# The stage in front of five attention units: folded weights, one score pass with queries on partitions, router and experts with queries on partitions

## The chip, the cores and the metric

The kernel runs on one Trainium2 chip, on 8 cores that each compute one sample of a batch of 8 and exchange nothing. The metric is the device time of the slowest core in microseconds (us).

## What is computed

Each sample has x (256 rows of 128), a context of 1601 rows of 128, one condition vector of 128 and a mask over the context. Four layers run one after the other. The change touches the first, which reads (cut):

```
nx = layer_norm(x, gamma, beta)
q, k, v = nx @ Wq, ctx @ Wk, ctx @ Wv
weights = softmax(q @ k.T / sqrt(128))              # over 1601 keys, one head
evidence = weights @ v
combined = concat(nx, evidence, cond)               # cond the same in each row
router_probs = softmax(combined @ router_W + router_b)        # 3 experts
h = silu(combined @ e_w1 + e_b1)                    # 3 x 256 wide
routed = sum_e router_probs[e] * (h[e] @ e_w2[e] + e_b2[e])
g = sigmoid(silu(combined @ gate_w1 + gate_b1) @ gate_w2 + gate_b2)
x = x + g * (routed @ out_w + out_b)
```

The other three hold five attentions of 16 heads of 8 (units 0 to 4: 0 and 2 over x itself, 1, 3 and 4 over the context, 3 with the mask) and two MLPs. Unit 1 projects its keys from layernorm(ctx), unit 3 from ctx, unit 4 from a layernorm of ctx with scale and shift.

## The kernel before, in words

Everything lives in SBUF. `plan()` writes one list of steps, STEPS, in TensorE's order; each engine walks that list and does its part of every step, so the list fixes the order on all engines. The stage in front of the units is written out by hand at the head of `plan()`; behind it a greedy planner picks the next step by the costs in COST and by when banks and inputs are free. It starts from the numbers in `busy` and `end`. Some context work (`ctx_values`, `ctx_ratio`, `ctx_keys`, `ctx_split` of units 3 and 4) is slotted in as extras with due times.

The front stage before: load the context in rows; transpose it on TensorE (L893) into ctxT; transpose the normed x; project keys (`proto_keys`, L902, key features on partitions) and values (`proto_values`, L910); project the query; one score pass with queries on partitions only to find each query's maximum (`proto_max`, L938, reduced by VectorE); a second score pass with keys on partitions (`proto_scores`, L876), in which a two-row product adds the negated maximum; exp on ScalarE; `proto_sums` (L1015) sums values by probabilities, with VectorE adding up the weights for the denominator and four products with ones spreading it (L1013). Then `sequence_columns` (L960) makes 18 products of a weight block with one condition column; the router's logits are computed with each router column spread by GpSimd to a 128-wide block (L801), so that every one of 128 partitions holds them (L1034, L1040); the experts' hidden layer follows (L1025), then the gate, the product of hidden and router probabilities on VectorE (L1554), `proto_mix` (L1063, L1066) and `proto_out`. VectorE adds to x and norms it for unit 0, one half of the 256 rows after the other (L1441 to L694).

Between these stand context steps for unit 1: GpSimd norms ctx_rows in place (L807); TensorE turns it again (`ctx_turn` "L1", L893); `ctx_keys` 1 projects it (L902); ScalarE reads the product out twice (L1241); `ctx_split` on GpSimd splits it into three bf16 parts (L840 to L842). SyncE's queue stores the parts to an image in DRAM (L740), waits for all six stores, and loads them back as k_stack (L763), which unit 1's score maxima need (`max`, L1128, reduced by VectorE at L1588). The step `ctx_ratio` (L832) later rescales the normed rows for unit 4.

Unit 0 begins with `turn` of block 1 (L918, read out into xT at L1269), then q, k, v (L1091), a split of q and k into bf16 parts (L1614 to L1616), stacks (L876), maxima (`self_max`, L1137, L1594), negated maxima (L1490 to L1492), scores, exp, values.

## Time and profile before

| | |
|---|---|
| median of 3 runs | 550.02 us (547.21 to 550.14) |
| the profiled execution's own time | 548.25 us |
| its span, core 4 (the slowest) | 546.4 us |
| spans of the 8 cores | 529.6 to 546.4 us |
| busy share of the span: TensorE, VectorE, ScalarE, GpSimd | 86%, 60%, 56%, 16% |
| chain that ended last: TensorE, ScalarE, VectorE, issue, DMA | 66%, 15%, 12%, 5%, 2% |
| TensorE instructions | 3490 |
| HBM read, written | 20.27 MB, 9.20 MB |

The span runs from the first to the last instruction of a core; the device time is 1.85 us longer than it in this execution. Busy shares are means over stages with different limits, so the stage in front must be read by itself: it covers roughly the first sixth of the span. The granted clock is a share of 2.4 GHz: 1.00 is 2.4 GHz, 0.50 is 1.2 GHz, and a value between is a mean of both over the stretch.

### The profile page before, as it was taken

The numbers are of one execution on the slowest core, as the hardware profiler recorded it, in microseconds if no ns is written. First come the engines' busy times: TensorE is split into PE (matmuls) and PEld (weight loads), VectorE is DVE, ScalarE is ACT, GpSimd is POOL, SyncE is SP. The second block draws the span as 40 slices with busy tenths as digits, with TensorE's granted clock in tenths as the row PEclk, the third lists the DMA queues.
The fourth block names the chain that finished last, engine by engine and source line by source line (L and its number), as shares of the span: only waits on it lengthen the run. The fifth ranks groups of instructions, "written<-read, shape, count | busy, mean of one in ns | idle before, by whom it ended". The sixth has DMA issues, their size and how long they took to land.

```text
span 546.4 us, 9675 instructions; the slowest of 8 cores (529.6 to 546.4 us)
## 1 busy us (share of the span) xinstructions
PE 468.8 (86%) x3490; PEld 258.6 (47%) x3490; DVE 325.2 (60%) x825; ACT 307.0 (56%) x428; POOL 87.5 (16%) x143
## 2 busy tenths in 40 slices
PE   1999797779889999997857878999998899899986
PEld 1548575636434434553545442344445445444433
DVE  4453557774786657660224579786765587668810
ACT  1331515475416576777454952476776567756684
POOL 6553005560000023220000000000622002200000
PEclk9998766766757888998876978699999899989998
DMA  7961004470000024700000000000363000000000
GB/s 203 324 189 49 1 4 91 96 237 1 0 1 2 0 57 126 241 2 1 1 1 2 1 0 1 2 1 1 111 192 121 1 1 1 1 1 2 6 1 6
DMA packets 10190, 28.45 MB, mean 52 GB/s; under 512 B 975, under 2 KB 3600, under 8 KB 9634
## 3 DMA queue, kind: packets, MB, share of 16 engines
q1 hardware_dynamic: 10146, 27.83, 17.9%
q8 instruction: 31, 0.51, 0.4%
q14 instruction: 13, 0.11, 0.1%
HBM read 20.27 MB, written 9.20 MB: 54 GB/s over the span
## 4 chain that ended last, share of the span: by engine, by line
PE 66%; ACT 15%; DVE 12%; issue 5%; DMA 2%; SPq 0%; ACTq 0%
PE ob L1172 15%; PE st L1152 14%; PE ring L1128 12%; PE st L876 6%; DVE chunk_max L1588 6%; ACT probs L1383 5%; PE st L910 3%; ACT q_stack L1376 3%; PE st L902 2%; PE ring L876 2%; DMA ctx_rows<-in_ctx 2%; PE ring L1184 1%; PE ob L1015 1%; PE st L893 1%; DVE chunk_max L1594 1%
## 5 line engine op out<-in xcount | busy, mean ns | idle before, releaser
L1588 DVE TENSOR_REDUCE chunk_max<-ring 128x1 f32<-128x401 f32 (+1 forms) x384 | 198.4, 568 | 75.2 <-PE ring L1128 72.8
L1383 ACT ACTIVATE probs<-st 128x1024 f32<-128x1024 f32 x172 | 174.8, 1024 | 77.9 <-PE st L1152 75.9
L1128 PE MATMUL ring<-k_stack,q_stack 128*128 128x401 bf16 (+1 forms) x384 | 115.3, 368 | 14.1 <-ACT q_stack L1376 5.9
L1172 PE MATMUL ob<-probs,v_ones 128*32 128x256 f32 (+1 forms) x1376 | 115.0, 407 | 10.1 <-ACT probs L1383 9.6
L1152 PE MATMUL st<-q_stack,k_stack 128*128 128x256 bf16 (+1 forms) x624 | 99.8, 287 | 1.9 <-ACT q_stack L1376 1.9
L1152 PEld LDWEIGHTS st<-q_stack,k_stack 128*128 128x128 bf16 (+1 forms) x624 | 61.4, 103 | 38.7 <-issue 18.0
L1128 PEld LDWEIGHTS ring<-k_stack,q_stack 128*128 128x128 bf16 x384 | 32.9, 101 | 87.7 <-issue 82.6
L840 POOL TENSOR_TENSOR kf<-kf,k_parts 128x401 f32<-128x401 f32 (+1 forms) x12 | 11.4, 954 | 271.3 <-ACT k_parts L1241 271.3
L1172 PEld LDWEIGHTS ob<-probs,v_ones 128*32 128x32 f32 (+1 forms) x1376 | 27.5, 109 | 52.1 <-ACT probs L1383 29.0
L1376 ACT ACTIVATE q_stack<-ring 8x512 bf16<-8x512 bf16 x40 | 23.6, 589 | 33.7 <-PE ring L1143 33.1
L876 PE MATMUL st<-parts,const_bits 128*128 128x128 bf16 x336 | 28.1, 257 | 4.6 <-DVE parts L1616 4.0
L1621 DVE RECIPROCAL den_inv<-ring 128x16 f32<-128x16 f32 x10 | 2.6, 256 | 47.3 <-PE ring L1184 47.3
L876 PEld LDWEIGHTS st<-parts,const_bits 128*128 128x128 bf16 x336 | 25.8, 118 | 7.7 <-DVE parts L1616 6.0
L1594 DVE TENSOR_REDUCE chunk_max<-ring 128x2 f32<-128x512 f32 x32 | 20.5, 685 | 9.8 <-PE ring L1137 9.8
L1359 ACT ACTIVATE q_stack<-st 64x512 bf16<-64x512 f32 x32 | 18.9, 591 | 6.8 <-PE st L876 6.5
L854 POOL TENSOR_SCALAR root<-rstd,root 128x1 f32<-128x1 f32 x18 | 6.1, 341 | 82.9 <-DVE rstd L1437 81.7
L1249 ACT ACTIVATE v_ones<-st 128x1024 f32<-128x1024 f32 (+1 forms) x8 | 6.5, 811 | 22.4 <-PE st L910 22.3
L893 PE MATMUL st<-const,ctx_rows 128*128 128x128 f32 (+1 forms) x39 | 7.6, 368 | 11.8 <-DMA ctx_rows<-in_ctx 11.8
L1137 PE MATMUL ring<-self_stack,q_stack 128*128 128x256 bf16 x64 | 12.8, 305 | 3.3 <-DVE chunk_max L1594 3.0
L910 PE MATMUL st<-main_weights,ctxT 128*128 128x128 f32 (+1 forms) x78 | 14.6, 366 | 0.0
L910 PEld LDWEIGHTS st<-main_weights,ctxT 128*128 128x128 f32 (+1 forms) x78 | 14.0, 275 | 0.5 <-issue 0.4
L1632 DVE TENSOR_TENSOR x<-x,ring 128x128 f32<-128x128 f32 x12 | 3.4, 285 | 17.7 <-PE ring L876 11.1
(189 smaller groups left out, 512.2 us busy)
## 6 DMA issues: line engine op xcount, KB each, us to landing
k_stack<-stack_image SPq DMA_DIRECT2D x6, 1601.0 KB, 10.6
stack_image<-k_parts SPq DMA_DIRECT2D x18, 400.2 KB, 6.1
main_weights<-in_weights_main SPq DMA_DIRECT2D x1, 2304.0 KB, 22.0
stack_image<-in_fixed_rows SPq DMA_DIRECT2D x8, 200.1 KB
const_bits<-in_const_bits SPq DMA_DIRECT2D x1, 1536.0 KB, 26.3
k_stack<-in_weights_proto SPq DMA_DIRECT2D x1, 1408.0 KB, 15.8
k_stack<-in_weights_sequence SPq DMA_DIRECT2D x1, 1284.5 KB, 12.5
ctx_rows<-in_ctx SPq DMA_DIRECT2D x1, 768.0 KB
```

The source lines that it names most:

```text
L876: ins = pe.matmul(dst, lhs, rhs, start=(n == 0), stop=(n == len(pairs) - 1), skip_group_check=True)
L893: ins = pe.transpose(buf[:, at:at + r], ctx_rows[0:r, t, :], ident[0:r, 0:r])
L910: ins = pe.matmul(buf[0:r, at:at + D], src[:, 128 * t:128 * t + r], weight, start=True, stop=True, skip_group_check=True)
L1128: pe.matmul(free_bank(step)[:, 0:n], q_stack[:, pair, par, half(s)], stack(u)[:, pair, c * MXW:c * MXW + n], start=True, stop=True).then_i ...
L1137: ins = pe.matmul(buf[:, par * T:(par + 1) * T], q_stack[:, pair, par, half(s)], stack(u)[:, pair, 0:T], start=True, stop=True, skip_group ...
L1152: ins = pe.matmul(buf[0:r, k * 2 * QH:(k + 1) * 2 * QH], stack(u)[:, BP * b + i, t * 128:t * 128 + r], q_stack[:, BP * b + i, :, half(s)], ...
L1172: ins = pe.matmul(ob[32 * k:32 * (k + 1), (at % 2) * T:(at % 2 + 1) * T], vx[VALUES_OF[u]][0:r, t, 2 * pair:2 * (pair + 1), :].rearrange(" ...
L1359: ins = act.activation(q_stack[at, pairs, par, half(s)], buf[at], ACT.Copy)
L1376: ins = act.activation(q_stack[at, BP * b:BP * (b + 1), par, half(s)], buf[at, 0:QH].unsqueeze(1).to_broadcast([MAXROWS, BP, QH]), ACT.Copy)
L1383: act.activation(p, buf, ACT.Exp, scale=SCALE8).then_inc(st_read, 1)
L1588: dve.tensor_reduce(chunk_max[:, i, par, c:c + 1], buf[:, 0:min(MXW, NC - c * MXW)], AX.X, ALU.max).then_inc(ring_read["dve"], 1)
L1594: dve.tensor_reduce(chunk_max[:, i, :, 0], buf.rearrange("p (s n) -> p s n", s=2), AX.X, ALU.max).then_inc(ring_read["dve"], 1)
```

## The change

What it does, part by part:

- The host hands in the context both transposed (`ctxT`) and in rows padded by tiles, and Wk, Wq and e_w2 transposed. The first order of the loads is x, const, mask, the first weights, ctxT in four pieces, columns, ctx_rows, proto weights, sequence weights. The 13 raw transposes of the context are gone.
- Wq and Wk are folded into one block (`proto_fold`), so the scores are (nx @ folded) @ ctx.T and `proto_keys` is gone. Values are summed over raw context rows, and Wv is applied once to the sum (`proto_ev`), so `proto_values` is gone.
- One score pass with queries on partitions (`proto_max`, 512 columns at a time) fills four banks for each half; VectorE takes maxima, ScalarE does one exp of 128x1601 with the running sum as output (`proto_exp`). The probabilities are then transposed by TensorE (`proto_turn`, 26 transposes), read out half by ScalarE, half by VectorE, and `proto_sums` runs over ctx_rows. The denominators are spread by one product with a diagonal (`proto_share`).
- e_w2 and out_w are folded (`proto_second`, six products), and out_w's part of the biases (`proto_row`); router logits have queries on partitions (eight products 3 wide); the experts' first half (`proto_begun`) is put ahead of the evidence; hidden times second weights goes straight to rows (`proto_mid`, `proto_out`), where the router's probabilities are one number per partition. GpSimd's nine spread blocks become one (`cond_spread`).
- The gate is a tanh in place of a sigmoid; ScalarE loads tables ahead of use by one-column activations (`set_wanted`).
- VectorE norms both halves together (`norm_both`), for block 0 and for block 1.
- Context statistics are cut into pieces; GpSimd norms into a second place (`ctx_norm`, lent from k_parts) after the router; `ctx_turn` "L1", `ctx_keys` 1 and `ctx_split` 1 leave the front stage and follow `add_bias` in the planner's side list, which puts them among unit 0's first maxima. `ctx_ratio_` norms the raw rows anew, with two operations per element in place of one.

```diff
@@ -122,48 +126,52 @@
...
-    for c in range(TURNS_OF_CTX):
-        add(("ctx_turn", "raw", c))
+    add(("proto_fold",))
...
-    for c in range(TURNS_OF_CTX):
-        add(("proto_keys", c))
...
-        for c in range(CHUNKS):
+        for c in range(WAYS):
             add(("proto_max", s, c))
-    for c in range(TURNS_OF_CTX):
-        add(("proto_values", c))
-    add(("proto_neg",))
-    add(("ctx_stats",))
-    add(("proto_scores", 0))
+        add(("proto_neg", s))
+        add(("proto_exp", s))
+    add(("ctx_stats", 0))
+    add(("proto_turn", 0))
+    add(("proto_turn", 1))
     for c in range(PROTO_TURNS):
-        if c + 1 < PROTO_TURNS:
-            add(("proto_scores", c + 1))
+        if c == 1:
+            add(("proto_share",))
+            add(("mask",))
+        if c == 3:
+            add(("proto_second",))
+            add(("proto_row",))
         add(("proto_sums", c))
+        if c + 1 < STATS:
+            add(("ctx_stats", c + 1))
+        if c + 2 < PROTO_TURNS:
+            add(("proto_turn", c + 2))
+    add(("ctx_aggr",))
     add(("proto_take",))
+    add(("proto_begun", 0))
+    add(("proto_ev",))
+    add(("proto_begun", 1))
...
     for s in range(HALVES):
-        add(("proto_gate", s))
-    for c in range(TURNS_OF_CTX):
-        add(("ctx_turn", "L1", c))
-    add(("proto_mix",))
-    add(("mask",))
+        add(("proto_mid", s))
     for s in range(HALVES):
         add(("proto_out", s))
-    for c in range(TURNS_OF_CTX):
-        add(("ctx_keys", 1, c))
-    for c in range(CHUNKS):
-        add(("ctx_split", 1, c))
-    busy = {"PE": 3.5, "DVE": 6.9, "ACT": 7.8, "POOL": 0.0}
...
-    end["k_loaded", 1] = 12.0 + LOAD
+    add(("proto_gate",))
+    for s in range(HALVES):
+        add(("proto_add", s))
+    add(("proto_norm",))
+    busy = {"PE": 0.0, "DVE": 5.5, "ACT": 0.0, "POOL": 8.0}
...
     biases_ = [("gates",), *(("biases", c) for c in range(len(PRODUCTS_IN_BIAS))), ("add_bias",)]
+    biases_ += [("ctx_turn", "L1", c) for c in range(TURNS_OF_CTX)] + [("ctx_keys", 1, c) for c in range(TURNS_OF_CTX)]
+    biases_ += [("ctx_split", 1, c) for c in range(CHUNKS)]
...
-        if biases_ and ("query", 0, HALVES - 1) in end:
+        if biases_ and ("self_keys", 0, HALVES - 1) in end:
             consider(0.5, biases_[0], "biases")
...
+            sp.dma_start(mask_in, A["mask"]).then_inc(mask_loaded, 16)
+            sp.dma_start(weights["first"], A["weights_first"]).then_inc(weights_loaded["first"], 16)
+            for c in range(WAYS):
+                at = slice(c * BANK, min((c + 1) * BANK, NC))
+                sp.dma_start(ctxT[0][:, at], A["ctxT"][:, at]).then_inc(ctxT_loaded[c], 16)
             sp.dma_start(columns[:], A["columns"]).then_inc(columns_loaded, 16)
-            sp.dma_start(weights["first"], A["weights_first"]).then_inc(weights_loaded["first"], 16)
-            for group in ("sequence", "proto"):
+            sp.dma_start(ctx_rows[:].rearrange("p t d -> p (t d)"), A["ctx_rows"]).then_inc(ctx_loaded, 16)
+            for group in ("proto", "sequence"):
                 sp.dma_start(weights[group], A["weights_" + group]).then_inc(weights_loaded[group], 16)
-            sp.dma_start(mask_in, A["mask"]).then_inc(mask_loaded, 16)
...
+            def ctx_root(step):
+                pool.wait_ge(ctx_loaded, 16)
                 pool.wait_ge(stats_ready, 1)
                 for t in range(CT):
                     r = rows_in(t)
-                    ins = pool.tensor_scalar(ctx_rows[0:r, t, :], ctx_rows[0:r, t, :], ctx_mv[0:r, t, 0:1],
+                    ins = pool.tensor_scalar(ctx_norm[0:r, t, :], ctx_rows[0:r, t, :], ctx_mv[0:r, t, 0:1],
                                              ctx_rstd[0:r, 0, t:t + 1], ALU.subtract, ALU.mult)
...
-                turn_is_full(pool, last_of("ctx_turn", "L1"))
+                pool.wait_ge(values_done, PROTO_TURNS)
                 pool.wait_ge(stats_ready, 1)
                 for t in range(CT):
                     r = rows_in(t)
-                    ins = pool.tensor_scalar(ctx_rows[0:r, t, :], ctx_rows[0:r, t, :], ctx_ratio[0:r, t:t + 1], None, ALU.mult)
+                    ins = pool.tensor_scalar(ctx_rows[0:r, t, :], ctx_rows[0:r, t, :], ctx_mv[0:r, t, 0:1],
+                                             ctx_rstd[0:r, 1, t:t + 1], ALU.subtract, ALU.mult)
...
             def proto_max(step):
                 _, s, c = step
                 ring_is_read(pe, ("proto_query",))
-                turn_is_read(pe, last_of("proto_keys"))
-                n = min(MXW, NC - c * MXW)
-                pe.matmul(free_bank(step)[:, 0:n], qf0[:, half(s)], kf[:, c * MXW:c * MXW + n], start=True,
+                pe.wait_ge(ctxT_loaded[c], 16)
+                at = slice(c * BANK, min((c + 1) * BANK, NC))
+                pe.matmul(wide0[s][:, at], qk[:, half(s)], ctxT[0][:, at], start=True, stop=True).then_inc(s0_full, 1)
...
+            def proto_turn(step):
+                c = step[1]
+                buf = free_turn(step)
+                for s in range(HALVES):
+                    pe.wait_ge(p0_ready, s + 1)
+                    for t in range(4 * c, min(4 * c + 4, CT)):
+                        r, at = rows_in(t), (t - 4 * c) * T + s * QH
+                        ins = pe.transpose(buf[0:r, at:at + QH], p0[:, s, 128 * t:128 * t + r], ident)
+                ins.then_inc(st_full, 1)
...
+            def second_of(s, n, buf):
+                hidden_there(n)
+                return pe.matmul(buf[:, (n // 2) * D:(n // 2 + 1) * D], hT[:, n, half(s)], second[:, n, :], start=False,
+                                 stop=(n % 2 == 1), skip_group_check=True)
+            def proto_mid(step):
+                s = step[1]
+                ring_is_read(pe, ("proto_row",))
+                turn_is_read(pe, ("proto_second",))
+                buf = free_bank(("proto_out", s))
+                pe.matmul(buf[:, 0:E * D], ones[0:1, :], second_row[:].rearrange("p e n -> p (e n)"), start=True, stop=False,
+                          skip_group_check=True)
+                for n in range(4):
+                    second_of(s, n, buf)
+            def proto_out(step):
+                s = step[1]
+                for n in range(4, 2 * E):
+                    ins = second_of(s, n, bank(step))
+                ins.then_inc(ring_full, 1)
...
+            def proto_exp(step):
+                s = step[1]
+                act.wait_ge(neg0_ready, s + 1)
+                act.activation(p0[:, s, :], wide0[s][:, 0:NC], ACT.Exp, scale=SCALE128, bias=neg0[:, s, 1:2],
+                               accum_out=share[:, s, 0:1]).then_inc(p0_ready, 1)
...
+            def norm_both(e):
+                for s in range(HALVES):
+                    ins = dve.bn_stats(pair_stat[:, s, :], x[:, s, :])
+                link(ins)
+                for s in range(HALVES):
+                    ins = dve.bn_aggr(mv[:, s, :], pair_stat[:, s, :])
+                link(ins)
+                v, minus_half, a = pair_root[:, 0, :], pair_root[:, 1, :], pair_root[:, 2, :]
+                link(newton(rstd[:], inverse_root_guess(rstd[:], [mv[:, :, 1]], [NORM_EPS[e]], v, minus_half, a),
+                            minus_half, a))
+                for s in range(HALVES):
+                    end_norm(dve, e, s)
...
+            def proto_add(step):
+                s = step[1]
+                ring_is_read(dve, ("proto_out", s))
+                ring_is_read(dve, ("proto_gate",))
+                link(dve.scalar_tensor_tensor(routed[:, s, :], gate_rows[:, s, :], 1.0, routed[:, s, :], ALU.add, ALU.mult))
+                tick(dve.scalar_tensor_tensor(x[:, s, :], routed[:, s, :], 0.5, x[:, s, :], ALU.mult, ALU.add))

```

How the list moves instructions. First TensorE at the end of the stage, before: the last products of the stage, unit 1's keys (st<-ctxT,main_weights), the two transposes of the normed x, and unit 0's first products.

```order
L876 MATMUL ring<-k_stack,k_parts 128x128 [waits ring_read_act]
L876 MATMUL ring<-k_stack,ones 128x128
L876 MATMUL ring<-k_stack,k_parts 128x128 [waits ring_read_act]
L876 MATMUL ring<-k_stack,ones 128x128
L902 MATMUL st<-ctxT,main_weights 128x512 [waits st_read,weights_main_loaded]
L902 MATMUL st<-ctxT,main_weights 128x512
L902 MATMUL st<-ctxT,main_weights 128x512 [waits st_read,weights_main_loaded]
L902 MATMUL st<-ctxT,main_weights 128x65
L918 MATMUL ring<-const,xn 128x128 [waits ring_read_act,xn_ready0]
L918 MATMUL ring<-const,xn 128x128 [waits ring_read_dve,xn_ready1]
L1091 MATMUL ring<-xT,main_weights 128x128 [waits ring_read_dve,ring_read_act]
L1091 MATMUL ring<-xT,main_weights 128x128 [waits ring_read_act]
```

The same place now (k_stack,hT is the gate's product; banks is the tensor that holds the ring):

```order
L1092 MATMUL banks<-second,hT 128x128 [waits hidden_ready] x4
L1117 MATMUL banks<-k_stack,hT 128x128 [waits ring_read_dve,st_read]
L1119 MATMUL banks<-k_stack,ones 128x128
L1117 MATMUL banks<-k_stack,hT 128x128
L1119 MATMUL banks<-k_stack,ones 128x128
L944 MATMUL banks<-const,xn 128x128 [waits ring_read_dve,xn_ready0,weights_main_loaded]
L944 MATMUL banks<-const,xn 128x128 [waits ring_read_dve,xn_ready1,weights_main_loaded]
L1138 MATMUL banks<-xT,main_weights 128x128 [waits ring_read_act] x2
L1138 MATMUL banks<-main_weights,xT 128x128 [waits ring_read_act]
L1138 MATMUL banks<-xT,main_weights 128x128 [waits ring_read_act] x2
L903 MATMUL st<-parts,const_bits 128x128 [waits st_read,const_loaded,parts_ready]
```

The four products of `ctx_keys` 1 have gone from between the stage and unit 0, as have the transposes of `ctx_turn` "L1" earlier in it.

TensorE in unit 0's first maxima now (banks<-self_stack,q_stack are the maxima, k_parts the normed context rows, st<-ctxT,main_weights the keys):

```order
L1184 MATMUL banks<-self_stack,q_stack 128x256
L917 MATMUL st<-const,k_parts 128x128 [waits st_read,ctx_normed]
L917 MATMUL st<-const,k_parts 128x128 x7
L1184 MATMUL banks<-self_stack,q_stack 128x256 [waits st_read,ring_read_dve]
L1184 MATMUL banks<-self_stack,q_stack 128x256
L1184 MATMUL banks<-self_stack,q_stack 128x256 [waits st_read,ring_read_dve]
L1184 MATMUL banks<-self_stack,q_stack 128x256
L1184 MATMUL banks<-self_stack,q_stack 128x256 [waits st_read,ring_read_dve]
L1184 MATMUL banks<-self_stack,q_stack 128x256
L917 MATMUL st<-const,k_parts 128x128 [waits st_read,ctx_normed]
L917 MATMUL st<-const,k_parts 128x128 x3
L917 MATMUL st<-const,k_parts 128x65
```

The keys' four products follow three maxima further on. Before, nothing stood between these maxima: thirteen transposes and four products have moved in.

GpSimd's order around unit 1's keys, before:

```order
L807 TENSOR_SCALAR ctx_rows<-ctx_rows,ctx_mv,ctx_rstd 128x128 [waits stats_ready,st_full]
L807 TENSOR_SCALAR ctx_rows<-ctx_rows,ctx_mv,ctx_rstd 128x128 x11
L807 TENSOR_SCALAR ctx_rows<-ctx_rows,ctx_mv,ctx_rstd 65x128
L840 TENSOR_TENSOR kf<-kf,k_parts 128x401 [waits st_read]
L841 CAST k_parts<-kf 128x401 [waits pool_step]
L842 TENSOR_TENSOR k_parts<-kf,k_parts 128x401 [waits pool_step]
```

and now:

```order
L833 TENSOR_SCALAR k_parts<-ctx_rows,ctx_mv,ctx_rstd 128x128 [waits stats_ready,ctx_loaded]
L833 TENSOR_SCALAR k_parts<-ctx_rows,ctx_mv,ctx_rstd 128x128 x11
L833 TENSOR_SCALAR k_parts<-ctx_rows,ctx_mv,ctx_rstd 65x128
L841 TENSOR_TENSOR main_weights<-main_weights,gates 128x128 [waits biases_ready]
L843 TENSOR_TENSOR main_weights<-main_weights,gates 128x128 x4
L847 TENSOR_TENSOR x<-x,biases 128x128 [waits xn_ready0]
L847 TENSOR_TENSOR x<-x,biases 128x128 [waits xn_ready1]
L850 MEMSET v_ones 128x3328 [waits values_done]
L867 TENSOR_TENSOR kf<-kf,k_parts 128x401 [waits st_read]
L868 CAST k_parts<-kf 128x401 [waits pool_step]
L869 TENSOR_TENSOR k_parts<-kf,k_parts 128x401 [waits pool_step]
```

Before, the split (kf, k_parts) came ahead of the work on main_weights and x; now it comes behind it, and behind a memset of v_ones.

## Rows read from the trace of the kernel before

**Rows 1.** Spans and mean granted TensorE clock of each die (core 4 is on die 1)
```profile
die 0 (median of its cores): 532.4 us, clock 0.908
die 1 (median of its cores): 543.9 us, clock 0.865
```

**Rows 2.** Busy time by stretch, core 4: PE, PEld, DVE, ACT, POOL, clock, DMA share, GB/s
```profile
12.00:47.00 35.00, 33.19 (x140) 21.19 (x139) 16.09 (x59) 11.07 (x17) 20.49 (x28) 1.00 0.78 234
47.00:64.00 17.00, 16.53 (x77) 14.32 (x75) 5.43 (x12) 3.09 (x5) 0.00 (x0) 0.76 0.01 3
...
88.00:104.00 16.00, 14.72 (x133) 13.78 (x134) 10.84 (x21) 9.54 (x26) 9.32 (x12) 0.68 0.69 146
104.00:140.00 36.00, 28.68 (x198) 17.01 (x195) 23.66 (x67) 20.19 (x32) 13.29 (x21) 0.66 0.33 97
```

**Rows 3.** Instructions in order of time, core 4: the landmarks of the sum
```profile
11.84 0.20 ACT L1235 ACTIVATE silu_cond<-columns 128x1 f32<-128x1 f32 x1 [9.84 <-DMA columns<-in_columns]
87.47 0.83 ACT L1269 ACTIVATE xT<-ring,seq_cols 128x128 f32<-128x128 f32 x2
103.71 0.96 PE L1137 MATMUL ring<-self_stack,q_stack 128*128 128x256 bf16 x6
139.95 0.78 PE L1128 MATMUL ring<-k_stack,q_stack 128*128 128x401 bf16 x3 [0.27 <-issue]
159.25 0.27 PE L1143 MATMUL ring<-const_bits,neg_cols 128*128 128x128 bf16 x1 [0.64 <-DVE chunk_max L1588]
```

**Rows 4.** Instructions in order of time, core 0: its first product
```profile
14.47 2.90 PE L893 MATMUL st<-const,ctx_rows 128*128 128x128 f32 x13 [14.47 <-DMA ctx_rows<-in_ctx]
```

**Rows 5.** Instructions in order of time, core 4: TensorE's and ScalarE's prices
```profile
11.77 2.90 PE L893 MATMUL st<-const,ctx_rows 128*128 128x128 f32 x13 [11.77 <-DMA ctx_rows<-in_ctx]
15.46 2.98 PE L902 MATMUL st<-ctxT,k_stack 128*128 128x512 f32 x8 [0.36 <-ACT ctxT L1241]
24.96 3.06 PE L910 MATMUL st<-k_stack,ctxT 128*128 128x128 f32 x26
40.92 1.99 PE L1015 MATMUL ob<-probs,v_ones 128*128 128x256 f32 x8
41.03 1.02 ACT L1296 ACTIVATE probs<-st 128x1024 f32<-128x1024 f32 x1 [4.06 <-PE st L876]
49.04 3.10 PE L960 MATMUL ring<-silu_cond,k_stack 128*128 128x1 f32 x16
58.56 1.89 PE L1025 MATMUL st<-k_parts,k_stack 128*128 128x256 f32 x8
62.96 1.28 ACT L1311 ACT_TABLE_LOAD   x1
96.60 1.25 PE L876 MATMUL ring<-main_weights,spread_cols 128*128 128x128 f32 x6
```

**Rows 6.** In order of time, core 4: VectorE in one norm (first, last), a stall, eight maxima
```profile
80.30 0.29 DVE L1441 BATCH_NORM_STATS2 stat<-x 128x6 f32<-128x128 f32 x1
82.81 0.35 DVE L694 TENSOR_SCALAR xn<-x,mv,rstd 128x128 f32<-128x128 f32 x1
106.97 3.22 DVE L1491 CAST neg_cols<-neg_max 128x8 bf16<-128x8 f32 x1
146.33 3.94 DVE L1588 TENSOR_REDUCE chunk_max<-ring 128x1 f32<-128x401 f32 x8 [0.61 <-PE ring L1128]
```

**Rows 7.** The DMA queue, and landing by line (KB, us): unit 1's keys
```profile
87.62 13.08 SPq L740 DMA_DIRECT2D stack_image<-k_parts  x6
107.89 0.94 SPq L763 DMA_DIRECT2D k_stack<-stack_image  x2
...
k_stack<-stack_image SPq DMA_DIRECT2D x6, 1601.0 KB, 10.6
```

**Rows 8.** Two lines by source (min/median/max ns): VectorE's split, GpSimd's rows
```profile
L1614 DVE TENSOR_TENSOR whole<-whole,parts x14: 279/292/1030, 89.2 to 473.2; 128x128 f32<-128x128 f32 x14
L807 POOL TENSOR_SCALAR ctx_rows<-ctx_rows,ctx_mv,ctx_rstd x13: 783/792/1412, 33.4 to 44.2; 128x128 f32<-128x128 f32 x12, 65x128 f32<-65x128 f32 x1
```

More of the change, by code:

```diff
@@ L365, in plan @@
             biases_.pop(0)
[L366 removed]
+            while biases_ and COST[biases_[0][0]][0] is None:
                 emit(biases_.pop(0))
@@ L1027, in by_experts, with proto_begun @@
                 return ins
+            def proto_begun(step):
+                c = step[1]
+                by_experts(free_turn(("proto_experts", c)), c, 0, xT[:])
             def proto_logits(step):
-                pe.wait_ge(router_ready, 1)
-                buf = free_turn(step)
-                for e in range(E):
-                    pe.matmul(buf[:, e * T:(e + 1) * T], router[:, 0, e, :], xT[:], start=(e % 2 == 0), stop=False,
-                              skip_group_check=True)
-                pe.wait_ge(weights_loaded["proto"], 16)
@@ L1037, in proto_logits @@
-                by_experts(free_turn(("proto_experts", 0)), 0, 0, xT[:])
-                pe.wait_ge(ev_ready, 1)
-                for e in range(E):
-                    ins = pe.matmul(buf[:, e * T:(e + 1) * T], router[:, 1, e, :], evT, start=False, stop=True,
-                                    skip_group_check=True)
-                ins.then_inc(st_full, 1)
+                ring_is_read(pe, ("proto_ev",))
+                pe.wait_ge(spread_ready, 1)
+                buf, of = free_bank(step), w("L0_xcond_router_W")
```

493 lines of the change are left out of this document (253 added, 240 removed).

## The prediction

> **What bounds it now.** I read the cores first. The profiled core 4 is on the slower die, whose clock is lower [rows 1]; I work on core 4 throughout, since the slowest core is the metric. Next the stretches: TensorE is busy 33.19 of 35 us from 12 to 47, 16.53 of 17 after that, and 28.68 of 36 in unit 0 [rows 2]. So TensorE's own work bounds the front stage until 64 us. From there dependent steps on VectorE and ScalarE leave it idle in turns. The landmarks [rows 3]: columns land at 11.84; the second half of xT for unit 0 is out at 88.30 (87.47 + 0.83); unit 0's first maximum starts at 103.71 (call that point S), unit 1's first at 139.95, and the negated maxima of unit 1's first batch are turned at 159.25. Behind that the work is the same before and after.
>
> The sum is made against the profiled execution (548.25 us, span 546.4), 1.8 us under the median of the runs shown.
>
> **The front stage anew, step by step.** Prices from [rows 5] unless said.
>
> 1. Start. 1.26 MB lie ahead of `columns` and in it, against 1.09 MB, in larger rows; I take its landing at 11.0. No row shows the new queue. From above it is bounded by core 0, where the first product waited for the context until 14.47 [rows 4]; from below by the bytes alone, 1.26 MB at the 234 GB/s of the stretch after 12 [rows 2], which from 2 us on is 7.4. This core's 11.84 is nearest. Transposes of the context (2.90), keys (2.98) and values (3.06) go.
> 2. ScalarE: silu 0.2, a table load 1.28, one column 0.2, `folded` 0.3, xT twice 0.4: 2.8, to 13.8. TensorE's query product and its copy (0.38): 1.1, to 14.9.
> 3. `proto_max`: 2 x 2.98, to 20.9; last maximum and two small steps 0.7; exp of 1601 columns. One of 1024 takes 1.02, so 1.6: 23.2. The first half's exp is hidden by the second half's products.
> 4. 22 of the 26 transposes remain at 2.90/13 = 0.223: 4.9. `proto_sums`, 13 tiles at 1.99 for 4: 6.5. `proto_share` 0.5. Seconds and row, 12 products 128 wide at 3.06/13 = 0.235: 2.8, plus 0.8 for the small ones' loads. Sum 15.5, to 38.7. The copies (0.6 each on ScalarE and VectorE) hide under the next transposes; without that cover each of four would cost 0.6. Before, both passes and sums ended at 47.
> 5. `proto_begun` 0 and 1, `proto_ev`: 8 products of 256 at 1.89/4 = 0.47: 3.8. `sequence_columns`: 15 products in place of 18; eight of them took 3.10, 0.39 each, and 0.235 is the price at full clock, so 3.5 to 5.8; I take 4.7. Logits, 8 tiny products that still load 128x128 of fp32: 1.9. `proto_experts`, 7 of 256: 3.5. Sum 13.9, to 52.6.
> 6. `proto_mid`, `proto_out`, `proto_gate`: 16 products 128 wide and two of 384. At 0.235 that is 5.2; at 1.25/3 = 0.42, the price of late rows, 8.4. I take 7.5, since this place shows the lower clock today: 60.1. ScalarE's silus of their inputs run one piece ahead.
> 7. Tanh 0.4, four adds 1.3, then `norm_both`. One norm takes from 80.30 to 83.16, 2.9 [rows 6]; both together have two more wide steps, three more small ones and two more aggregates: 4.3. Turn and xT 1.2. Sum 7.2, to 67.3.
> 8. GpSimd norms the context behind the router, from about 51: 13 instructions at 0.79 to 1.41 [rows 8], so until 62 to 66, across VectorE's adds and norm. A VectorE instruction with both inputs in SBUF took 0.292 as a rule and 1.03 beside GpSimd's split [rows 8]. Four adds and part of the norm meet the last of them: 1.5, from 0 to 5. xT: 68.8 in place of 88.3, so **19.5 saved** (15 to 24 with the landing and the clock).
>
> The memsets of GpSimd start only with `columns`, so the first norm no longer waits for one; it ends long before xT needs it and is costed at nothing. The gain hangs on step 2 instead.
>
> **From xT to S.** Before 15.4 us. The split of unit 1's keys no longer runs beside VectorE's splits of q and k, which took up to 1.03 instead of 0.29 [rows 8]; but TensorE was busy 14.72 of 16 us there [rows 2], so only the first wait goes: **2.4 saved** (0 to 5). S comes at 81.8.
>
> **Unit 0, and the wait that comes in.** Before, S to unit 1's first maximum was 36.2 us. Now 13 transposes and 1601 key columns stand in it: 2.90 + 2.98 at full clock [rows 5], half as long again at 0.66, and 4 to 5 us of ScalarE's reads. A stall goes: a cast stood 3.22 us behind a memset of GpSimd [rows 6], while now the cast comes later in it. By itself this path would take some 37 to 38.
>
> The keys of unit 1 take longer. Before, their chain began at 87.62, in front of unit 0 [rows 7]: stores, the wait for them, the loads issued at 107.89, landing 10.6 later, at 118.5. That was 30.9 us from the last read of the keys, and 21.5 us ahead of their use. Now the keys are read out at about S + 14: three maxima, the first transposes, three maxima, the rest, three maxima, the products, two pairs of reads. So they are there at S + 44.9. It becomes the wait that ends last: 44.9 instead of 36.2, **8.7 given back** (4 to 13). SyncE's queue has nothing else to do there, but behind this wait stand all of unit 1's maxima, and `ctx_ratio_` on GpSimd follows the split, so that it meets both norms for unit 1; the wait for the keys covers that.
>
> **Unit 1's first batch.** Before, its 32 maxima and what stood between took 19.3 us, because the other half's transposition, query and stacks were done in the middle. Now these are done during the wait, and maxima run at 3.94/8 = 0.49 [rows 6]: 15.8. With a later product moved ahead: **4.0 saved** (0 to 5).
>
> Sum: -19.5 - 2.4 + 8.7 - 4.0 = -17.2. 548.25 - 17.2 = 531.0 in the profiled execution; against the median, 550.0 - 17.2 = 532.8. I say **532.5**. About 0.5% (2.75 us) is what a measurement of this kernel can tell from no change.
>
> **Rivals.**
> - *GpSimd blocks VectorE for good.* Each dependent step of `norm_both` waits for a GpSimd instruction in flight, and in unit 0 the thirteen of `ctx_ratio_`, each 0.8 to 1.4, alternate with the two norms for unit 1. For it: 0.292 against 1.03 [rows 8]. Against it: most steps are tiny, and at unit 0 the key wait covers them. Price: step 8 at 5 (+3.5), and unit 0's own path at 37.5 + 13 x 0.9 = 49, 4.3 past the keys: 532.5 + 7.8 = **540**. Chance 0.2. The Trainium skill, SBUF — State Buffer, Who interferes with whom, says just this: an instruction of VectorE with two SBUF inputs and one of GpSimd that reads SBUF exclude each other for the whole of it.
> - *The keys arrive in time.* ScalarE reads them at S + 11, the stores drain 3 us faster, and full clock saves 4 in the front: first maximum at S + 39, so -6 - 4: **522.5**. For it: the clock is 1.00 until 47 [rows 2]. Against it: 0.66 in unit 0. Chance 0.16.
> - *The front doesn't shrink*, because the loads now bound it: xT waits for the main weights, last but one in the queue. They would have to land after 84 us, and today the DMA share is 0.01 from 47 on [rows 2]. Chance 0.02, at **549.5**.
> - *Slower.* The new stage has more short steps with TensorE idle between them, and TensorE falls to its lower level (0.50, 1.2 GHz) and stays. Price: 45 us of its work at a mean of 0.85 become 76, less 6 hidden: +25; unit 0's 43 at 0.67 [rows 2] become 58: +14. 532.5 + 39 = **571**. It decides from +17.5, about half of that. Against it: no stretch is under 0.66 today [rows 2]. Chance 0.02.
>
> **How the numbers follow.** The forecast has 0.60, with 525 to 540 as its own range. The range takes in the blocked case and most of the early one: **521 to 543**. Faster by over 0.5%: 0.60 + 0.2 + 0.16 = 0.96, less 0.01 for mixtures: 0.95. Same 0.03, slower 0.02.
>
> **What the profile should show.** `columns` near 11; xT out at 65 to 72; TensorE's work until the last sum ending near 39, the experts near 53; unit 0's first maximum at 78 to 85; keys' first store about 14 behind it, loads 20 behind the store, and unit 1's first maximum right at their landing, some 45 behind S, with a wait for DMA in front of it. Steps wrong would show as: a store later than S + 17; adds and norm stretched to 0.9 a step; a granted clock of 0.5 in the front. The forecast falls if xT comes after 76, or if the keys land 20 us before use or 20 after.

## The result

The changed kernel took 521.61 us (median of 4 runs, 521.11 to 523.08) against 550.08 for the kernel before (4 runs, 547.21 to 551.72): ratio 0.9473, 95% interval 0.9432 to 0.9514. The profiled execution took 523.08 us with a span of 521.2, 25.2 under the one of before. In some executions one die runs at a lower clock and the whole takes some per cent longer, as in the profile of before, where die 1 was 11.5 us behind die 0 [rows 1], and from here on medians and ratios are of the executions without such a gap. Both kernels were run again: so taken, the kernel before has 538.4 us (11 executions, 536.35 to 539.41), the changed kernel 522.24 (4, 521.90 to 522.71), ratio 0.9692 (0.9664 to 0.9721), which is 15 to 18 us less. So the change is worth 16.6 us (538.4 x 0.0308), and the first comparison, with 28.5 between its medians and 25.2 between its two profiles, holds more than the change.

The dies of the changed kernel, the answer to [rows 1]:

```profile
die 0 (median of its cores): 518.4 us, clock 0.899
die 1 (median of its cores): 518.5 us, clock 0.897
```

Its stretches on core 5, the slowest (columns as in [rows 2]):

```profile
11.00:40.00 29.00, 24.04 (x100) 16.36 (x101) 14.66 (x50) 9.69 (x17) 21.28 (x11) 0.94 0.90 284
40.00:54.00 14.00, 14.00 (x72) 12.75 (x72) 3.60 (x22) 2.95 (x7) 0.24 (x1) 0.76 0.34 72
54.00:67.00 13.00, 7.20 (x41) 4.94 (x39) 6.84 (x29) 3.72 (x9) 9.99 (x13) 0.86 0.00 1
67.00:81.00 14.00, 13.66 (x136) 12.77 (x136) 5.42 (x21) 10.19 (x27) 0.00 (x0) 0.76 0.01 2
81.00:125.00 44.00, 34.62 (x250) 23.03 (x249) 25.85 (x70) 26.72 (x44) 25.12 (x33) 0.81 0.51 132
143.00:223.00 80.00, 74.35 (x655) 36.97 (x654) 54.89 (x125) 57.45 (x75) 15.45 (x28) 0.96 0.29 73
```

TensorE is full from 40 to 54 and then, while VectorE adds and norms, busy 7.2 of 13 us. The landmarks, in order of time on core 5, the answers to [rows 3]:

```profile
10.61 0.20 ACT L1284 ACTIVATE silu_cond<-columns 128x1 f32<-128x1 f32 x1 [8.59 <-DMA columns<-in_columns]
66.96 0.81 ACT L1319 ACTIVATE xT<-banks,seq_cols 128x128 f32<-128x128 f32 x2 [4.35 <-PE banks L944]
80.56 0.38 PE L1184 MATMUL banks<-self_stack,q_stack 128*128 128x256 bf16 x2
125.22 0.68 PE L1175 MATMUL banks<-k_stack,q_stack 128*128 128x401 bf16 x3
142.36 0.26 PE L1190 MATMUL banks<-const_bits,neg_cols 128*128 128x128 bf16 x1 [0.63 <-DVE chunk_max L1672]
268.82 0.82 PE L1184 MATMUL banks<-self_stack,q_stack 128*128 128x256 bf16 x6
```

xT is out at 67.77 (66.96 + 0.81), S is 80.56, unit 1's first maximum at S + 44.7. No wait for the DMA stands at that maximum. The last row is unit 2's first maximum; call it S2.

Inside the front, in order of time, and what VectorE and GpSimd did in unit 0 (the answers to [rows 5, 6]):

```profile
14.96 5.02 PE L961 MATMUL st<-ctxT,qk 128*128 128x512 f32 x8 [0.47 <-ACT qk L1326]
19.81 2.96 PE L961 MATMUL banks<-ctxT,qk 128*128 128x512 f32 x8
49.27 5.19 PE L1057 MATMUL st<-evT,k_stack 128*128 128x256 f32 x14
60.71 0.39 ACT L1377 ACTIVATE gate_rows<-banks 128x256 f32<-128x256 f32 x1 [4.91 <-PE banks L1119]
62.59 0.49 DVE L1517 BATCH_NORM_STATS2 pair_stat<-x 128x6 f32<-128x128 f32 x2
66.02 0.60 DVE L720 TENSOR_SCALAR xn<-x,mv,rstd 128x128 f32<-128x128 f32 x2
84.19 2.97 DVE L1594 CAST neg_cols<-neg_max 128x8 bf16<-128x8 f32 x1
84.25 2.87 POOL L850 MEMSET v_ones<- 128x3328 f32 x1
```

The first four products of `proto_max` took 5.02 and the second four 2.96. And the cast that the prediction took for freed still takes 2.97 us beside the memset.

**Where the time went, by landmark.** The second profile of the kernel before is the fair partner. Its core 5, the slowest, in order of time:

```profile
89.49 0.46 ACT L1269 ACTIVATE xT<-ring,seq_cols 128x128 f32<-128x128 f32 x1 [1.78 <-PE ring L918]
103.35 0.82 PE L1137 MATMUL ring<-self_stack,q_stack 128*128 128x256 bf16 x6
139.06 0.67 PE L1128 MATMUL ring<-k_stack,q_stack 128*128 128x401 bf16 x3 [0.49 <-issue]
157.96 0.26 PE L1143 MATMUL ring<-const_bits,neg_cols 128*128 128x128 bf16 x1 [0.63 <-DVE chunk_max L1588]
285.88 0.82 PE L1137 MATMUL ring<-self_stack,q_stack 128*128 128x256 bf16 x6
```

| stretch | before [rows 3], core 4 | before again, core 5 | changed, core 5 | changed less before | changed less before again |
|---|---|---|---|---|---|
| start to xT | 88.3 | 90.0 | 67.8 | -20.5 | -22.2 |
| xT to S | 15.4 | 13.4 | 12.8 | -2.6 | -0.6 |
| S to first maximum of unit 1 | 36.2 | 35.7 | 44.7 | +8.4 | +9.0 |
| first batch of unit 1 | 19.3 | 18.9 | 17.1 | -2.2 | -1.8 |
| from there to S2 | 135.9 | 127.9 | 126.5 | -9.5 | -1.5 |
| S2 to the end of the span | 251.2 | 250.0 | 252.4 | +1.2 | +2.4 |
| span | 546.4 | 535.9 | 521.2 | -25.2 | -14.7 |

S2 of the first profile of before is at 295.18 on core 4:

```profile
295.18 0.88 PE L1137 MATMUL ring<-self_stack,q_stack 128*128 128x256 bf16 x6
```

The two columns at the right differ by 10.5 us, and 8.0 of it is one line: the same work of unit 1 took 135.9 us on core 4 of the first profile and 127.9 on core 5 of the second. The granted clock there was 0.83 in the first, from 160 to 240, and 0.98 in the second, from 158 to 238:

```profile
160.00:240.00 80.00, 76.87 (x589) 36.59 (x589) 49.96 (x111) 51.28 (x61) 15.45 (x28) 0.83 0.25 73
```

```profile
158.00:238.00 80.00, 74.32 (x666) 38.20 (x666) 55.12 (x126) 57.81 (x76) 15.45 (x28) 0.98 0.24 73
```

TensorE finished 589 products in 80 us in the one and 666 in the other. The table stands for the slowest core of each profile. Over the eight cores of the changed kernel the stretch from S to unit 1's first maximum is not one number: it is 44.6 to 44.7 on five of them, 42.6 on core 3 and 40.9 on cores 0 and 7.

### The profile page after: what moved, and what is told of

Same layout as the page of the kernel before. It is cut to its first block, busy times and chain, and to the rows that moved or that the text cites. A ratio compares the mean times of both kernels' runs of the same rounds, so it can differ in the third digit from the quotient of the medians.

```text
span 521.2 us, 9577 instructions; the slowest of 8 cores (516.3 to 521.2 us)
## 1 busy us (share of the span) xinstructions
PE 442.8 (85%) x3454; PEld 244.3 (47%) x3454; DVE 306.2 (59%) x802; ACT 303.0 (58%) x426; POOL 94.6 (18%) x136
## 4 chain that ended last, share of the span: by engine, by line
PE 64%; ACT 14%; DVE 14%; issue 6%; DMA 1%; SPq 1%; ACTq 0%
PE banks L1219 16%; PE st L1199 14%; PE banks L1175 11%; DVE chunk_max L1672 7%; ACT probs L1442 5%; PE st L903 4%; ACT q_stack L1435 3%; PE st L934 2%; DVE chunk_max L1678 2%; PE banks L1231 2%; PE st L1057 2%; ACT q_stack L1418 1%; PE banks L1138 1%; PE banks L903 1%; PE banks L1041 1%
## 5 line engine op out<-in xcount | busy, mean ns | idle before, releaser
L1672 DVE TENSOR_REDUCE chunk_max<-banks 128x1 f32<-128x401 f32 (+1 forms) x384 | 198.2, 568 | 67.5 <-PE banks L1175 64.5
L1175 PE MATMUL banks<-k_stack,q_stack 128*128 128x401 bf16 (+1 forms) x384 | 114.3, 363 | 14.3 <-DVE chunk_max L1672 6.8
L1219 PE MATMUL banks<-probs,v_ones 128*32 128x256 f32 (+1 forms) x1376 | 112.2, 399 | 9.0 <-ACT probs L1442 8.6
L1199 PEld LDWEIGHTS st<-q_stack,k_stack 128*128 128x128 bf16 (+1 forms) x624 | 60.1, 102 | 38.1 <-issue 17.2
L1175 PEld LDWEIGHTS banks<-k_stack,q_stack 128*128 128x128 bf16 x384 | 33.1, 102 | 87.5 <-issue 82.8
L1219 PEld LDWEIGHTS banks<-probs,v_ones 128*32 128x32 f32 (+1 forms) x1376 | 27.5, 109 | 49.9 <-ACT probs L1442 28.0
L1435 ACT ACTIVATE q_stack<-banks 8x512 bf16<-8x512 bf16 x40 | 23.6, 590 | 33.9 <-PE banks L1190 33.4
L1678 DVE TENSOR_REDUCE chunk_max<-banks 128x2 f32<-128x512 f32 x32 | 20.6, 686 | 9.5 <-PE banks L1184 9.5
L1418 ACT ACTIVATE q_stack<-st 64x512 bf16<-64x512 f32 x32 | 18.9, 591 | 3.2 <-PE st L903 2.9
L1184 PE MATMUL banks<-self_stack,q_stack 128*128 128x256 bf16 x64 | 13.2, 309 | 4.8 <-DVE chunk_max L1678 3.4
L833 POOL TENSOR_SCALAR k_parts<-ctx_rows,ctx_mv,ctx_rstd 128x128 f32<-128x128 f32 (+1 forms) x13 | 10.2, 805 | 21.3 <-DVE ctx_rstd L1534 21.3
L934 PEld LDWEIGHTS st<-main_weights,ctxT 128*128 128x128 f32 (+1 forms) x78 | 12.9, 256 | 0.9 <-ACT probs L1442 0.8
L944 PE MATMUL banks<-const,xn 128*128 128x128 f32 x16 | 5.1, 345 | 9.7 <-issue 5.8
```

Source lines behind the costliest of these rows:

```text
L934: ins = pe.matmul(buf[0:r, at:at + D], src[:, 128 * t:128 * t + r], weight, start=True, stop=True, skip_group_check=True)
L1175: pe.matmul(free_bank(step)[:, 0:n], q_stack[:, pair, par, half(s)], stack(u)[:, pair, c * MXW:c * MXW + n], start=True, stop=True).then_i ...
L1184: ins = pe.matmul(buf[:, par * T:(par + 1) * T], q_stack[:, pair, par, half(s)], stack(u)[:, pair, 0:T], start=True, stop=True, skip_group ...
L1199: ins = pe.matmul(buf[0:r, k * 2 * QH:(k + 1) * 2 * QH], stack(u)[:, BP * b + i, t * 128:t * 128 + r], q_stack[:, BP * b + i, :, half(s)], ...
L1219: ins = pe.matmul(ob[32 * k:32 * (k + 1), (at % 2) * T:(at % 2 + 1) * T], vx[VALUES_OF[u]][0:r, t, 2 * pair:2 * (pair + 1), :].rearrange(" ...
L1418: ins = act.activation(q_stack[at, pairs, par, half(s)], buf[at], ACT.Copy)
```

## The experiments

### Both kernels again, and does the front decide the later clock?

> The changed kernel once more, for its landmarks on all eight cores. Theory A (the heavier front of the kernel before costs granted clock in unit 1, the lighter one no longer does): 521 to 523 us, both dies within 1% of each other, and from the negated maxima of unit 1's first batch to unit 2's first maximum 126 to 129 us on every core. Theory B (a die of that one chip was slow by chance): the same time, but one die may be 10 us longer here too.

> The kernel before once more, for its landmarks on all eight cores. Theory A: about 550 us, with the slower cores at 135 us or more from the negated maxima of unit 1's first batch to unit 2's first maximum and the quicker ones at 128. Theory B: all eight cores near 532 us in most runs, so about 535.

Measured: the changed kernel 522.24 us, the kernel before 537.95 (5 executions) as a run of its own and 538.4 beside the changed one. Its profile:

```profile
die 0 (median of its cores): 532.8 us, clock 0.908
die 1 (median of its cores): 532.9 us, clock 0.907
```

Theory A's "slower cores at 135 us or more" are not there: that stretch takes 126.3 to 129.7 on the eight cores. Two kernels asked whether the front is what lowers unit 1's clock. In the first, 44 products with no use:

```diff
 def proto_gate(step):            # TensorE
     hidden_there(2 * E)
+    pe.wait_ge(weights_loaded["main"], 16)
+    for _ in range(44):
+        pe.matmul(st[:, 0, 0:512], main_weights[:, 0:128], ctxT[0][:, 0:512], start=True, stop=True, ...)
```

> 44 more fp32 products of 512 columns on TensorE in front of the gate's product, with no use for their result: 44 x 0.43 = 19 us at full clock, up to 23 at a lower one, all on the path. Theory A (a longer stretch of dense TensorE work in the front is paid again in unit 1): 521.6 + 21 + 8 = 550 us, unit 1 stretched to 135 us on the slowest cores, granted clock there under 0.9. Theory B (the later clock does not hang on the front): 521.6 + 21 = 542.6 us, unit 1 at 126 to 128.

Measured: 559.12 us (558.94 to 559.22), 36.9 more than the changed kernel. On core 0, in order of time and by stretch:

```profile
59.44 37.93 PE L1116 MATMUL st<-ctxT,main_weights 128*128 128x512 f32 x88
```

```profile
60.00:100.00 40.00, 38.84 (x96) 17.49 (x94) 1.87 (x7) 1.10 (x2) 4.04 (x6) 1.00 0.00 0
178.00:258.00 80.00, 74.22 (x656) 37.13 (x656) 55.75 (x127) 57.37 (x75) 15.45 (x28) 0.97 0.25 73
```

An fp32 product of 512 columns stands in the trace as two records of 0.43, so 44 of them cost 37.9 us, and my 19 to 23 was half of it. All 36.9 us lie in front of xT (out at 105.5 on core 0, 37.8 later), at a granted clock of 1.00; unit 1 then ran at 0.97. Its stretch to S2 took 127.9 us on core 0 and 126.5 on three others; the changed kernel has both values too, 126.3 to 128.0 over its cores. Theory A falls: 38 us of dense products cost nothing later.

The second kernel lets TensorE stand still:

```diff
 def proto_gate(step):            # ScalarE
+    for n in range(16):
+        act.activation(kf[:, 0:1024], ctxT[0][:, 0:1024], ACT.Copy).then_inc(idled, 1)
+        act.wait_ge(idled, n + 1)
```

> 16 reads of 1024 columns on ScalarE in front of the gate's tanh, each waiting for the one before, with no use for their result: 16 x 1.07 = 17 us in which TensorE stands still. Theory A: 521.6 + 17 = 538.6 us or some us less, since a rested TensorE gets a higher clock in unit 0 and unit 1. Theory B: 538.6 us, unit 1 as in the changed kernel.

Measured: 534.66 us (7 executions), 12.4 more. xT is out 11.9 later, at 79.66: of 17 us, some 5 fill the 4.91 that ScalarE stood idle before the tanh (row above). S to the first maximum was 44.5, unit 1's clock 0.97. A rested TensorE gained nothing behind either. Both runs say that this stage's length adds to the end, and no more. What lowered the clock of unit 1 in the first profile is left open.

### What ends the 44.7 us: the landing, or TensorE's order?

```diff
 image = images[STACK_OF[u]].rearrange("a s r n -> (s r) a n")     # SyncE
+if u == 1:
+    for g in range(GROUPS):
+        sp.dma_start(stack(u)[:, GP*g:GP*(g+1), 0:NC], image[:, GP*g:GP*(g+1), :]).then_inc(loaded_once, 16)
+    sp.wait_ge(loaded_once, 16 * GROUPS)
```

> The changed kernel with the two loads of unit 1's keys done twice, one pair after the other: the keys land 11.4 us later. Theory C (in the changed kernel the keys are there 2 to 7 us before unit 1's first maximum, which waits for TensorE's own order: the second half's query, values and stacks stand in front of it): unit 1's first maximum moves by 4 to 9 us, 522.2 + 6.5 = 528.7 us. Theory D (as predicted, the landing is what ends last): it moves by the whole 11.4, 533.6 us.

Measured: 531.49 us, 9.3 more. Core 5 in order of time:

```profile
109.30 0.94 SPq L791 DMA_DIRECT2D k_stack<-stack_image  x2
123.26 0.91 SPq L795 DMA_DIRECT2D k_stack<-stack_image  x2
132.72 7.54 PE L1181 MATMUL banks<-k_stack,q_stack 128*128 128x401 bf16 x16 [7.55 <-DMA k_stack<-stack_image]
```

The keys come in two loads, one for each group of heads, and the first maximum waits for the first load alone (`keys_there`). The second pair is issued when both loads of the first have landed, so each load comes 14.0 us later than it would (123.26 - 109.30). The maximum moved by 7.5 of these (125.22 to 132.72; another 1.4 came between the first batch and S2). So in the changed kernel the keys were there some 6 us before their first use, and what ended last was TensorE's order: theory C, at the high end of its 2 to 7. The second load itself took 9.5 us to the maximum, which puts the landing of the first in the changed kernel, issued at 108.45, near 118. What stood there in the changed kernel shows TensorE on core 5 in order of time:

```profile
118.43 0.39 PE L903 MATMUL st<-parts,const_bits 128*128 128x128 bf16 x4
118.65 0.28 PE L944 MATMUL banks<-const,xn 128*128 128x128 f32 x1
120.81 0.49 PE L1138 MATMUL banks<-xT,main_weights 128*128 128x128 f32 x2 [1.88 <-ACT xT L1317]
121.13 2.06 PE L934 MATMUL st<-main_weights,ctxT 128*128 128x128 f32 x10
122.98 2.40 PE L903 MATMUL st<-parts,const_bits 128*128 128x128 bf16 x24
125.22 0.68 PE L1175 MATMUL banks<-k_stack,q_stack 128*128 128x401 bf16 x3
```

The second half's transposition, query, values and stacks, 6.6 us, now come before the first maximum. Before, they came behind it. The planner put them there, since it takes 17 us from the end of the split to the landing and so held the maxima for late. One number undoes that:

```diff
-DRAIN, HOP, LOAD = 0.2, 0.06, 17.0
+DRAIN, HOP, LOAD = 0.2, 0.06, 10.0
```

> The changed kernel with the planner's guess of the time from split to landing at 10 us instead of 17, which puts unit 1's first maxima in front of the second half's query, values and stacks, as they were before the change. Theory C: the first maximum starts at about 120.5 or at the landing, S + 40 to 42, the rest of the first batch takes 19 instead of 17.1 us: 520 to 522 us. Theory D: the first maximum stays at S + 44.7, with a wait for the DMA in front of it, and the time at 522 or above.

Measured: 520.36 us (3 executions; ratio 0.9681, 0.9637 to 0.9726), 1.9 less. On core 6, S is 79.55 and

```profile
118.30 0.72 PE L1175 MATMUL banks<-k_stack,q_stack 128*128 128x401 bf16 x3 [0.52 <-issue]
```

with no wait for the DMA: the first maximum at S + 38.8, the first batch 18.9 us. Theory C. The landing is close by here: on cores 1, 3 and 4 the maximum does wait for it, by 0.4 to 1.1 us, at S + 36.1 to 38.1, as on core 1:

```profile
116.04 0.69 PE L1175 MATMUL banks<-k_stack,q_stack 128*128 128x401 bf16 x3 [1.06 <-DMA k_stack<-stack_image]
```

But only 1.9 of these 6 us reach the end. The postponed work takes 1.8 of them back in the first batch; on core 6 another 3.4 go in unit 1's stretch to S2, 129.9 us in place of 126.5 (four other cores have 126.5 to 126.7), and why is not shown.

Then the move alone was undone:

```diff
     add(("proto_norm",))
+    # (cut) ctx_turn "L1", ctx_keys 1 and ctx_split 1 here, out of the list of work beside unit 0, the planner's starting numbers to match
```

> The changed kernel with only the move undone: transposes, products, reads and split of unit 1's keys stand in front of unit 0 again. GpSimd's norm of the context ends at 64.0, so xT comes at about 72 instead of 67.8, the split runs beside VectorE's again (+0.5 to 2), and from S to unit 1's first maximum it is 36 us instead of 44.7. Theory C: 522 +- 1.5 us, the move is worth nothing, since the keys' work is only put elsewhere. Theory D: the move costs its 8.7 us of landing less the 4 of the front, so undoing it gives 518 us.

Measured: 525.66 us (3 executions), 3.4 more; both theories missed. Core 1 in order of time:

```profile
67.86 4.78 PE L931 MATMUL st<-ctxT,main_weights 128*128 128x512 f32 x8 [0.79 <-ACT ctxT L1296]
74.90 0.83 ACT L1324 ACTIVATE xT<-banks,seq_cols 128x128 f32<-128x128 f32 x2
90.84 0.82 PE L1189 MATMUL banks<-self_stack,q_stack 128*128 128x256 bf16 x6
125.41 0.72 PE L1180 MATMUL banks<-k_stack,q_stack 128*128 128x401 bf16 x3 [0.20 <-issue]
```

xT waits not only for the keys' products (4.78 at this clock) but also for ScalarE's four reads in front of it, and comes 8.0 later. xT to S is 15.1 us again, 2.3 more (13.8 to 14.1 on the other cores, 1 to 2 more), and VectorE's split steps beside GpSimd's take up to 1.02 us again. S to the first maximum is 34.6, so that at unit 1's first maximum the two kernels are level (125.41 against 125.22); the loss comes behind it, 3.2 us in the first batch and 2.0 more to S2 (2.8 come back behind it), and why is not shown. So on the profiled cores unit 0 without the keys' work takes 34.6; that work adds 4.2 (max_sooner's 38.8), the order of the second half another 5.9. Together 44.7.

A version meant to beat both puts the keys' work where TensorE was idle from 60.7 to 66.5:

```diff
     add(("proto_take",))
+    add(("ctx_root",))            # was behind proto_logits
 ...
     add(("proto_norm",))
+    # (cut) ctx_turn "L1" and ctx_keys 1, first half; the second half and ctx_split 1 lead the work beside unit 0
```

> A version meant to beat both: the reciprocal roots of the context are made right after the values' result, so that GpSimd norms the context from about 43 to 54; its 13 transposes and the first half of unit 1's keys stand behind the gate's product, where TensorE was idle from 60.7 to 66.5, and the second half of the keys in front of the biases. The keys land at about S + 20. Theory C: S to unit 1's first maximum falls from 44.7 to 37 or 38, S itself moves by 0 to 2: 516 us. Theory D: more, since no landing is left: 514. Rival: ScalarE's reads of the keys (3.7 us) come in front of xT and of the stacks and cost all that: 520.

Measured: 518.61 us (517.48 to 518.91), ratio 0.9642 (0.9613 to 0.9672), 3.6 under the changed kernel. GpSimd norms the context early, TensorE transposes at 60.68, and on core 4, where S is 83.32, unit 1 starts at S + 34.4:

```profile
42.69 10.14 POOL L836 TENSOR_SCALAR k_parts<-ctx_rows,ctx_mv,ctx_rstd 128x128 f32<-128x128 f32 x13 [10.83 <-DVE ctx_rstd L1537]
60.68 1.59 PE L920 MATMUL st<-const,k_parts 128*128 128x128 f32 x13
117.76 0.67 PE L1178 MATMUL banks<-k_stack,q_stack 128*128 128x401 bf16 x3 [0.20 <-issue]
```

The rival took its part: xT and S come 1.3 and 2.8 later, behind ScalarE's reads.

### GpSimd beside VectorE

```diff
     ins.then_inc(ctx_normed, 1)
+    pool.wait_ge(values_done, PROTO_TURNS)
+    pool.memset(vx[1][:], 1.0).then_inc(vx_ready, 1)      # was behind the work on main_weights and x
```

> The changed kernel with GpSimd's memset of the second value tensor put right behind its norm of the context, in front of its work on the gated weights. In the changed kernel VectorE's cast of unit 0's first maxima took 2.97 us beside that memset. If the memset is what holds the cast: the cast takes 0.2 to 0.6 and the time is 522.2 - 2.7 = 519.5 us. If it was another wait: 522 us, the cast still near 3.

Measured: 524.57 us (524.18 to 526.14), 2.3 more, against a forecast of 2.7 less. VectorE and GpSimd on core 3 in order of time:

```profile
63.28 3.73 DVE L1492 TENSOR_SCALAR pair_root<-mv 128x2 f32<-128x2 f32 x1
64.13 2.86 POOL L837 MEMSET v_ones<- 128x3328 f32 x1
87.44 0.19 DVE L1593 CAST neg_cols<-neg_max 128x8 bf16<-128x8 f32 x1
```

The cast is short now, so it was the memset that held it. But a step of the norm on two columns is held in its place, until the memset ends at 66.99, and xT comes at 70.97. This is so on all eight cores, 3.3 to 3.8 us each; on core 3 the held step is there 0.85 us before the memset's own row begins, and why it waits in that part is not shown. The 2.8 us of the cast were worth nothing: S to the first maximum is 44.7 as before the edit. What is held on the path costs, what is held off it doesn't. The Trainium skill, SBUF — State Buffer, Who interferes with whom, says that casts and `tensor_scalar` of VectorE in a two-port mode and GpSimd shut each other out for a whole instruction; the memset's rows agree. The next run's don't: beside GpSimd's TENSOR_SCALAR the same two forms took their usual 0.23 (the cast of a split) and 0.17 us (the step on two columns).

```diff
+    link(ins)
+    for t in range(CT):           # the same 13 instructions a second time
+        ins = pool.tensor_scalar(ctx_norm[0:r, t, :], ctx_rows[0:r, t, :], ...)
     ins.then_inc(ctx_normed, 1)
```

> The changed kernel with GpSimd's 13 instructions on the context done twice, the second time with the same result, so that GpSimd is busy until about 74 instead of 64: beside all of VectorE's norm of both halves and beside its splits of q and k. Rival of the prediction (each step of VectorE waits for an instruction of GpSimd in flight): 13 steps and 12 splits at 0.4 to 0.8 more each, 522.2 + 5 to 10 = 527 to 532 us. Theory (this form of GpSimd, with one tensor in, leaves VectorE nearly alone; the forms with two tensors in and the memset don't): 522.2 + 0.5 = 522.7 us, VectorE's steps within 0.1 us of their usual time.

Measured: 522.68 us (522.20 to 523.32), 0.4 more, which is within the spread of the runs. GpSimd is busy from 64.51 to 74.83; on core 5 in order of time, and then the last step of VectorE's splits by source (min/median/max ns):

```profile
64.51 10.32 POOL L838 TENSOR_SCALAR k_parts<-ctx_rows,ctx_mv,ctx_rstd 128x128 f32<-128x128 f32 x13
```

```profile
L1705 DVE TENSOR_TENSOR parts<-whole,parts x14: 291/293/453, 70.1 to 447.6; 128x128 bf16<-128x128 f32 x14
```

At most 0.16 us more than usual, where GpSimd's split with two tensors in had made 1.03 of 0.29 [rows 8]. The rule of the Trainium skill (SBUF — State Buffer, Who interferes with whom) that stood beside the prediction's first rival speaks of any GpSimd instruction that reads SBUF; with this form, which reads one tensor, the trace doesn't agree: no step waited for a whole 0.79. The rival's other half, `ctx_ratio_` beside the norms for unit 1, is in the changed kernel's own trace: its 13 instructions run from 99.58 to 109.68 on core 5, and the steps of the norm beside them take 0.14 to 0.29 us, as without them.

`gap_and_memset` joins keys_in_gap and memset_early.

> keys_in_gap and memset_early together. If both work on the path by themselves: 518.6 - 2.7 = 515.9 us. If ScalarE's reads of the keys or TensorE hide what the cast gives back: 518.6.

Measured: 517.62 us (515.74 to 519.78), which keys_in_gap's 517.48 to 518.91 does not tell apart. Here the memset runs from 51.66, ahead of the norm, and holds neither the norm (done at 66.8 on core 2) nor the cast (0.35). xT comes at 70.98 on core 2 and at 68.3 to 69.6 on the others, right behind ScalarE's reads of the keys, so the cast's stall is worth nothing here either.

### The norm of both halves

```diff
-    norm_both(1)
+    for s in range(HALVES):
+        norm(1, s)
```

> The changed kernel with the two halves normed one after the other, as before the change, in place of together. In the changed kernel both together took 4.0 us, from 62.6 to 66.6; one norm took 2.9 before the change, so two take 5.8: xT at 69.6 instead of 67.8, and 522.2 + 1.8 = 524 us. If something else than the norm sets xT: 522.2.

Measured: 523.28 us (521.83 to 524.04), 1.0 more, at the edge of what the spread tells apart. On core 2 xT comes at 69.5, 1.7 later, as expected, and S only 0.9 later (81.43): xT to S is 11.9, where the changed kernel has 11.5 to 12.9 over its cores. Under the second half's norm TensorE does no more for unit 0 than turn the first half, since both transposes stand in front of the query.

## Right and wrong, by the prediction's steps

**The size.** Forecast -17.2 us. Between the kernels run again it was -16.6, between the first medians -28.5. The step that failed for the stated number is the base: "behind that the work is the same before and after" is true of the work, but its time on the profiled core was 8 us longer than the same work takes at 0.98. The prediction read that die 1 was the slower [rows 1] and asked only which core sets the time, not whether the changed kernel would show the same gap. 521.6 stands at the low end of the range for that reason, 0.6 us inside it, which is luck. That 17.2 and 16.6 are close is luck in part as well: against the second profile of before the front gave 2.7 us more than forecast, the other three terms together 4.3 less, and 0.9 went behind them.

**The front: right, with errors that cancel.** Forecast xT at 68.8, measured 67.8. Columns 11.0 against 10.6. `proto_max` ended at 22.8 and not 20.9: its first half took 5.02 where the rows of before gave 2.98. The last sum came at 39.3 (38.7), the experts at 54.5 (52.6), the gate's product at 60.7 (60.1). From the tanh to xT: 7.1 us against 7.2 and 1.5 for the port. That 1.5 was too much: the four adds took 0.29 to 0.40 each, 0.2 in all over their usual time, and in norm_twice this form of GpSimd's instruction left VectorE nearly alone too.

**xT to S.** -2.4 forecast; -2.6 against the profiled core, -0.6 against the second. keys_early gives 2.3 on its slowest core and 1 to 2 on the others.

**Unit 0 and the wait: the right number for the wrong reason.** S + 44.9 was forecast and S + 44.7 came. The step that failed is "it becomes the wait that ends last". The keys were not read out at S + 14: they were at S + 9.1 (89.63). The load that the first maximum needs was there some 6 us before it (load_twice), at S + 36 to 38 where max_sooner waits for it, and not at S + 44.9. What ended last was TensorE's order, with 6.6 us of the second half's work in front of the first maximum. The changed kernel's written order of TensorE holds this, and no row of before could show it; the prediction did count that this work is done "during the wait", and still gave unit 0's own path 37 to 38 us without it. Also "a stall goes" missed twice: the cast stayed at 2.97, and memset_early shows that it costs nothing.

**Unit 1's first batch.** -4.0 forecast, -2.2 and -1.8 measured: 17.1 us and not 15.8.

**The rivals.** GpSimd blocking VectorE for good is refuted in the form that the change brings (norm_twice, and `ctx_ratio_` in the changed kernel), and shown for the memset. "The keys arrive in time" gave 522.5, near the 521.6 that came, and is half right as a mechanism: the keys were read at S + 9.1 and there by about S + 38, but they gained nothing, as TensorE's order held the first maximum at S + 44.7 and not S + 39; and the clock from 40 to 54 was 0.76, not full. The front shrank; no stretch of it had a clock at the lower level.

## What to carry to other kernels

Before a sum is made against a profiled core, compare the stretches behind the change between the cores: if the same work takes 8 us more on one, the base is not the kernel's alone, and the sum belongs on the difference. When a load comes in parts, ask which part the waiting instruction needs: the last one landed up to 14 us behind the issue, the first within 10. When work is moved into another stage, list what the scheduler now places ahead of the instruction that waits; a guess of 17 us for a landing moved 6 us of work without a line of the diff saying so. And a stalled instruction is worth its stall only on the path: here one memset cost nothing beside a cast and 3 us beside a norm.
